# Attention with 64-wide heads: next group normalised and transposed at the end of the group before, modulation ahead of the exponentials, second value tiles ahead of the weighted values

## Chip, cores and metric

One core of one Trainium2 chip. The metric is the device time of one execution in microseconds (us). The engines are named as in the profile: PE (TensorE, the matrix engine), DVE (VectorE), ACT (ScalarE), POOL (GpSimd) and SP (SyncE, here the queue of DMA transfers).

## The reference, cut to what matters

Four conditioned layers run one after the other on 32 sequences of 128 tokens, 128 wide. The change lies in the attention of the fourth layer, which has 16 heads of width 64:

```python
mod = silu(c) @ W_mod + b_mod
sh_msa, sc_msa, g_msa, sh_mlp, sc_mlp, g_mlp = split(mod, 6, axis=-1)
h = layernorm(x) * (1.0 + sc_msa) + sh_msa
q, k, v = split(h @ W_qkv, 3, axis=-1)                # 128 -> 3 x 1024
attn = softmax(einsum('bqhd,bkhd->bhqk', q, k) * 64 ** -0.5)
out = einsum('bhqk,bkhd->bqhd', attn, v).reshape(Bq, Tq, 1024)
x = x + g_msa * (out @ W_out + b_out)
```

A feed-forward layer follows it. All of it is in float32, but for the bf16 copies of queries and keys that serve only to find the maxima of the softmax.

## The kernel before

The kernel runs the layers as stages with a barrier between them. The stage in question is `attention64` (L1469). It takes the sequences in 16 groups of two (`G3 = 2`); `g` counts groups, `n` sequences, `b` is the sequence in its group. Each engine has its own program, in an order written out by hand; semaphores tie them together. On each engine, group 0 is written out, a loop (`Fori`) of seven rounds does two groups a round, and the last group is written out again.

For one group:

- DVE normalises the two sequences into `xn` (`norm`, L1619), PE transposes them into the two banks `m_ps` (`transposed`, L1719), and ACT modulates them into `ht` (`modulate`, L1563).
- PE makes eight tiles of queries and keys (`project_qk`, L1725) and four tiles of values (`project_v`, L1736) from `ht`, in turn in the two banks `m_ps`. ACT copies each tile out (`evacuate`, L1571) and makes the bf16 copies of queries and keys (`high`, L1576).
- For the sequence to come, PE computes the scores from the bf16 copies, in two halves (`scores`, L1744). DVE finds the maxima of each half (`tops`, L1625), PE turns them (`turn_tops`, L1757), DVE copies them (`top_by_head`, L1633).
- PE computes the float32 scores by key with the maxima taken off, in two halves (`scores_by_key`, L1763), ACT takes the exponentials (`exps`, L1585), and PE sums them (`sums`, L1793).
- DVE takes the reciprocal of the sums (`invert`, L1646), SP spreads it over partitions by eight DMA transfers a sequence (L1537), PE multiplies exponentials with values, in two halves (`weighted`, L1781), and DVE divides (`divide`, L1637).
- One group later PE projects (`project_out`, L1804) into `num_ps`, the same bank that the weighted values use; DVE reads it, gates it and adds it to the tokens (`residual`, L1653), and takes statistics for the next stage (`stats`, L1663). POOL adds the gated bias to the tokens once `xn` is made (`bias`, L1544).

The bank pair `m_ps` has seven uses a group and bank (`USES = 7`): one by the transposes, four by queries and keys, two by values. Each use waits until ACT has read the one before. `num_ps`, `sum_ps`, `xn` and `ht` exist once.

On PE, the first sequence of a group goes (before the change): first half of the scores by key, the transposes of the next group, first half of the next sequence's scores, the query tiles, first half of the weighted values of the sequence before, second half of the scores, the key tiles, second half of the scores by key, second half of the weighted values, `turn_tops`, `sums`. The second sequence goes: first half of the scores by key, the first two value tiles, first half of the scores, `project_out` of the group before, second half of the scores, then

```python
if b == 1 and not first:
    pe.wait_ge(s.gated, g)
if before:
    weighted(n - 1, 1 - b, p_before, 0)
```

where `s.gated` says that DVE has read the projection; then the second two value tiles, second half of the scores by key, second half of the weighted values, `turn_tops`, `sums`. The transposes wait for `s.xn` and for ACT to have read both banks:

```python
pe.wait_ge(s.xn, u + 1)
for b in range(G3):
    pe.wait_ge(free[b], USES * u)
```

DVE's part of a second sequence ends with `divide`, the second half of `tops`, `stats`, `top_by_head`; the next group begins with `norm`, `divide` and `invert`.

Of the kernel before, what the change touches and what calls it, by code (L numbers as in the profile page):

```python
# [30 lines left out]
NG3 = NB // G3  # L31
# [57 lines left out]
def apart(engine):  # L89

    engine.nop(nofuse=True)  # L91
# [177 lines left out]
def prepare(nc, m, function):  # L269

    nc.scalar.activation(m.spare[:, m.spares:m.spares + 1], m.eps[:], function)
    m.spares += 1
# [1196 lines left out]
def attention64(nc, m, io):  # L1469
# [10 lines left out]
    with ExitStack() as ctx:  # L1480
# [78 lines left out]
        @block.scalar  # L1559
        def _(act):  # L1560
            deviation(nc, act, m, s, False, ACT.Exp)

            def modulate(u):  # L1563
                for b in range(G3):
                    act.wait_ge(s.xt, u * G3 + b + 1)
                    apart(act)
                    nc.scalar.activation(ht[:, T * b:T * (b + 1)], m_ps[b][:, 0:T], ACT.Identity,  # L1567
                                         scale=m.a3[:, bass.ds(u * G3 + b, 1)],
                                         bias=m.b3[:, bass.ds(u * G3 + b, 1)]).then_inc(free[b], 1)

            def evacuate(u, p, first, last):  # L1571
                for i in range(first, last):
                    act.wait_ge(s.filled, (2 * USES - G3) * u + i + 1)
                    nc.scalar.copy(tile_dst(p, i), m_ps[i % 2][:]).then_inc(free[i % 2], 1)  # L1574

            def high(u, p):  # L1576

                if not (isinstance(u, int) and u < 2):
                    act.wait_ge(s.s_mm, NQ * G3 * (u - 1))
                for i in range(2):  # L1580
                    for slot in range(2):
                        act.wait_ge(free[slot], USES * u + 3 + 2 * i)
                    nc.scalar.copy(qk_high[p][:, i, :, :], qk[p][:, i, :, :]).then_inc(s.high, 1)

            def exps(n, b, banks):  # L1585
                for c in banks:
                    act.wait_ge(s.t_mm, n * NQ + c + 1)
                    if not (isinstance(n, int) and n < 2):
                        act.wait_ge(s.o_mm, 2 * (n - 1))
                    nc.scalar.activation(probs[b][:, BANK * c:BANK * (c + 1)], t_ps[c % 2][:], ACT.Exp,  # L1590
                                         scale=SCALE64).then_inc(t_free[c % 2], 1)

            def step(g, p, more):
                for b in range(G3):
                    n = g * G3 + b
                    exps(n, b, (0,))
                    if more and b == 0:
                        modulate(g + 1)
                    exps(n, b, (1,))
                    if more:  # L1600
                        evacuate(g + 1, 1 - p, *((0, NJ) if b == 0 else (NJ, NJ + 2 * G3)))
                    exps(n, b, (2, 3))
                    if more and b == 0:
                        high(g + 1, 1 - p)

            modulate(0)
            evacuate(0, 0, 0, NJ + 2 * G3)
            step(0, 0, True)
            with act.Fori(0, NG3 // 2 - 1) as i:
                step(2 * i + 1, 1, True)  # L1610
                step(2 * i + 2, 0, True)
            step(NG3 - 1, 1, False)
            prepare(nc, m, ACT.Sqrt)

        @block.vector
        def _(dve):
            reciprocal_deviation(nc, dve, m, s, False)

            def norm(u):  # L1619
                dve.wait_ge(s.xt, u * G3)  # L1620
                for b in range(G3):
                    last = normed(nc, m, xn[:, b, :], m.x[:, bass.ds(u * G3 + b, 1), :], u * G3 + b, False)
                last.then_inc(s.xn, 1)
# [9 lines left out]
            def top_by_head(n, b):  # L1633
                dve.wait_ge(s.top_mm, n + 1)
                nc.vector.tensor_copy(top_t[b][:], t_ps[0][:, 0:T]).then_inc(s.top_t, 1)  # L1635
# [28 lines left out]
                dve.wait_ge(s.x, g + 1)  # L1664
                token_stats(nc, dve, bn, s.bn, s.stats, m.x, m.stats, g, G3)

            def step(g, more):
                for b in range(G3):
                    n, first = g * G3 + b, isinstance(g, int) and g == 0
                    follows = b == 0 or more  # L1670
                    if more and b == 0:
                        norm(g + 1)
                    if not first:
                        divide(n - 2, b, 1)
                    if b == 1 or not first:
                        invert(n - 1)
                    if follows:
                        tops(n + 1, 1 - b, 0)
                    if b == 1 and not first:
                        residual(g - 1)  # L1680
                    if b == 1 or not first:
                        divide(n - 1, 1 - b, 0)
                    if follows:
                        tops(n + 1, 1 - b, 1)
                    if b == 1 and not first:
                        stats(g - 1)
                    if follows:
                        top_by_head(n + 1, 1 - b)

            def first_high():  # L1690

                for i in range(NJ):
                    dve.wait_ge(free[i % 2], 2 + i // 2)
                    side, j = i // (NJ // 2), 2 * (i % (NJ // 2))
                    cast = nc.vector.tensor_copy(qk_high[0][:, side, j:j + 2, :], qk[0][:, side, j:j + 2, :])
                    if i % (NJ // 2) == NJ // 2 - 1:
                        cast.then_inc(s.high, 1)

            norm(0)
            first_high()  # L1700
            dve.wait_ge(s.clear, G3)
            for half in range(2):
                tops(0, 0, half)
            top_by_head(0, 0)
            step(0, True)
            with dve.Fori(0, NG3 // 2 - 1) as i:
                step(2 * i + 1, True)
                step(2 * i + 2, True)
            step(NG3 - 1, False)
            divide(NB - 2, 0, 1)  # L1710
            invert(NB - 1)
            divide(NB - 1, 1, 0)
# [5 lines left out]
        def _(pe):  # L1718
            def transposed(u):  # L1719
# [3 lines that stand above are left out]
                    nc.tensor.transpose(m_ps[b][:, 0:T], xn[:, b, :], m.ident[:]).then_inc(s.xt, 1)  # L1723
# [88 lines left out]
            q_tiles, k_tiles = range(NJ // 2), range(NJ // 2, NJ)  # L1812
            v_tiles = range(NJ, NJ + G3), range(NJ + G3, NJ + 2 * G3)

            def step(g, p, more):

                for b in range(G3):
                    n, first = g * G3 + b, isinstance(g, int) and g == 0
                    follows = b == 0 or more
                    p_before, before = p if b else 1 - p, b == 1 or not first  # L1820
                    scores_next = (n + 1, 1, g, p) if b == 0 else (n + 1, 0, g + 1, 1 - p)
                    scores_by_key(n, b, p, 0)
                    if more and b == 0:
                        transposed(g + 1)
                    if more and b == 1:
                        project_v(g + 1, v_tiles[0])
                    if follows:
                        scores(*scores_next, 0)
                    if more and b == 0:
                        project_qk(g + 1, q_tiles)  # L1830
                    if b == 1 and not first:
                        project_out(g - 1)
                    if b == 1 and follows:
                        scores(*scores_next, 1)
                    if b == 1 and not first:
                        pe.wait_ge(s.gated, g)
                    if before:
                        weighted(n - 1, 1 - b, p_before, 0)
                    if b == 0:
                        scores(*scores_next, 1)  # L1840
                    if more and b == 0:
                        project_qk(g + 1, k_tiles)
                    if more and b == 1:
                        project_v(g + 1, v_tiles[1])
                    scores_by_key(n, b, p, 1)
                    if before:
                        weighted(n - 1, 1 - b, p_before, 1)
                    if follows:
                        turn_tops(n + 1, 1 - b)
                    sums(n, b)  # L1850

            keep_running(nc, m, s_ps[0][:], 3)
            transposed(0)
# [4 lines left out]
            scores(0, 0, 0, 0, 1)  # L1858
            project_v(0, v_tiles[1])
            turn_tops(0, 0)  # L1860
            step(0, 0, True)
            with pe.Fori(0, NG3 // 2 - 1) as i:
                step(2 * i + 1, 1, True)
                step(2 * i + 2, 0, True)
            step(NG3 - 1, 1, False)
            for half in range(2):
                weighted(NB - 1, 1, 1, half)
            project_out(NG3 - 1)
# [120 lines left out]
```

## Time and profile before

| what | value |
|---|---|
| median of 3 runs | 1355.95 us (1355.78 to 1358.99) |
| the profiled execution's own time | 1355.46 us |
| its span in the profile | 1353.7 us |
| PE busy | 1183.3 us, 87% of the span |
| DVE, ACT, POOL busy | 790.0 us (58%), 631.7 us (47%), 286.3 us (21%) |
| barrier before the stage ends, first transposes of the stage | about 762 us, 767.43 us |
| last projection of the stage starts | 1272.47 us |

The span is what the profile sees of one execution; the execution's own time is a little longer. A line of the timeline gives the start of an instruction, or of several alike in a row, their length, the engine, the line of the kernel, the operation with output and input, how many they are, and in brackets how long the engine had been idle before and what ended that. The lengths of matmuls are modelled and overlap the next one's start, so times from start to start are the safer measure.

### The profile page before, as it was taken

What the parts mean: (1) busy time and instruction counts of PE and PEld (TensorE: products, weight loads), DVE (VectorE), ACT (ScalarE), POOL (GpSimd) and SP (SyncE); (2) the same over time, 40 slices, a digit from 0 to 9 for tenths busy, and PEclk for the clock granted to TensorE, in tenths of its full rate; (3) what the DMA queues carried; (4) which work ended last, traced back from release to release, by engine and by line L of the source; (5) the groups of instructions that cost most, each with busy time, mean ns of one, the idle gap of its engine ahead of it and who ended that gap; (6) DMA issues with size and microseconds to landing.
All of it is one profiled execution on the core that took longest, in us unless ns stands there. A gap on an engine that the chain in (4) does not pass through costs nothing. (4 is left out here: it accounts for less than half of the span.)

```text
span 1353.7 us, 35138 instructions
## 1 busy us (share of the span) xinstructions
PE 1183.3 (87%) x13914; PEld 818.9 (60%) x13914; DVE 790.0 (58%) x1575; ACT 631.7 (47%) x1081; POOL 286.3 (21%) x307
## 2 busy tenths in 40 slices
PE   5699898798789888799886689999999999999698
PEld 2356656566356666456675456666676666666466
DVE  6578888633267778545487645555555556555322
ACT  2144443353354544343377555455544545553163
POOL 6435432010334250011364300000000000000131
PEclk9899999999799999999999899999999999998899
DMA  7543443000444442000100201111111111111101
GB/s 260 120 95 88 102 101 74 2 1 0 108 95 96 109 108 62 1 1 0 63 2 1 124 17 36 41 34 31 31 39 39 31 31 31 40 37 32 32 24 39
DMA packets 41472, 73.72 MB, mean 54 GB/s; under 512 B 8144, under 2 KB 29072, under 8 KB 37776
## 3 DMA queue, kind: packets, MB, share of 16 engines
q1 hardware_dynamic: 40880, 71.17, 21.2%
q8 instruction: 82, 1.34, 0.4%
q10 hardware_dynamic: 480, 0.96, 0.2%
q14 instruction: 30, 0.25, 0.1%
HBM read 40.59 MB, written 14.73 MB: 41 GB/s over the span
## 5 line engine op out<-in xcount | busy, mean ns | idle before, releaser
L569 DVE TENSOR_REDUCE top<-att_s_ps 128x8 f32<-128x1024 f32 x128 | 156.2, 1220 | 66.9 <-PE att_s_ps L706 66.9
L1732 PE MATMUL att_m_ps<-att_ht,w 128*128 128x256 f32 x512 | 121.0, 390 | 13.1 <-ACT att_ht L1567 13.1
L489 ACT ACTIVATE att_probs<-att_t_ps,all_masked_cols 128x1024 f32<-128x1024 f32 x64 | 71.3, 1115 | 114.3 <-PE att_t_ps L733 114.3
L487 ACT ACTIVATE att_probs<-att_t_ps,all_masked_cols 128x1024 f32<-128x1024 f32 x64 | 71.3, 1115 | 104.8 <-PE att_t_ps L733 104.8
L1732 PEld LDWEIGHTS att_m_ps<-att_ht,w 128*128 128x128 f32 x512 | 89.3, 189 | 36.8 <-ACT att_ht L1567 14.2
L1590 ACT ACTIVATE att_probs<-att_t_ps 128x512 f32<-128x512 f32 x128 | 71.4, 599 | 85.0 <-PE att_t_ps L1776 85.0
L1651 DVE RECIPROCAL att_recip<-att_sum_ps 128x512 f32<-128x512 f32 x32 | 107.3, 3353 | 3.8 <-PE att_sum_ps L1800 1.7
L1574 ACT COPY att_qk<-att_m_ps 128x512 f32<-128x512 f32 x128 | 75.0, 586 | 68.6 <-PE att_m_ps L1732 68.6
L1772 PEld LDWEIGHTS att_t_ps<-att_qk 64*128 64x128 f32 x1024 | 78.8, 189 | 45.5 <-issue 29.6
L1550 POOL TENSOR_TENSOR tokens<-tokens,att_gated_bias 128x256 f32 (+1 forms) x16 | 11.7, 729 | 407.4 <-DVE att_xn L303 407.4
L1772 PE MATMUL att_t_ps<-att_qk 64*128 64x128 f32 x1024 | 96.5, 307 | 0.4 <-DVE att_top_t L1635 0.4
L1004 PE MATMUL mlp_out_ps<-w,mlp_hidden 128*128 128x128 f32 x768 | 89.2, 275 | 0.0
L1004 PEld LDWEIGHTS mlp_out_ps<-w,mlp_hidden 128*128 128x128 f32 x768 | 87.6, 192 | 1.4 <-issue 1.4
L1629 DVE TENSOR_REDUCE att_top<-att_s_ps 128x4 f32<-128x512 f32 x128 | 81.1, 676 | 11.7 <-PE att_s_ps L1752 11.7
L745 PE MATMUL att_o_ps<-att_probs,v_pad 128*32 128x128 f32 x2048 | 69.2, 275 | 20.6 <-issue 20.6
L1789 PE MATMUL att_num_ps<-att_probs,att_v 128*64 128x128 f32 x1024 | 71.8, 283 | 14.0 <-DVE att_ot L1641 8.0
L1641 DVE TENSOR_TENSOR att_ot<-att_num_ps,att_spread 128x512 f32<-128x512 f32 x64 | 44.0, 688 | 65.3 <-DMA att_spread<-att_recip 37.9
L752 PE MATMUL att_o_ps<-att_probs,ones 128*32 128x128 f32 x2048 | 82.0, 278 | 0.0
L1574 ACT COPY att_v<-att_m_ps 128x512 f32<-128x512 f32 x64 | 36.3, 601 | 95.0 <-PE att_m_ps L1741 95.0
L745 PEld LDWEIGHTS att_o_ps<-att_probs,v_pad 128*32 128x32 f32 x2048 | 52.9, 109 | 40.9 <-issue 25.4
L728 PE MATMUL att_t_ps<-q_stack,k_stack 64*128 64x128 bf16 x1024 | 73.5, 221 | 0.8 <-DVE att_top_t L575 0.8
L733 PE MATMUL att_t_ps<-att_top_t,pair_row 64*128 64x128 bf16 x1024 | 72.9, 220 | 0.0
(247 smaller groups left out, 2348.8 us busy)
## 6 DMA issues: line engine op xcount, KB each, us to landing
att_spread<-att_recip SPq DMA_DIRECT2D x256, 64.0 KB, 2.0
q_scratch<-att_q_parts SPq DMA_DIRECT2D x16, 384.0 KB, 3.2
k_scratch<-att_k_parts SPq DMA_DIRECT2D x16, 384.0 KB, 6.1
q_stack<-q_scratch SPq DMA_DIRECT2D x32, 192.0 KB
k_stack<-k_scratch SPq DMA_DIRECT2D x32, 192.0 KB
q_stack<-q_scratch SPq DMA_DIRECT2D x32, 128.0 KB
k_stack<-k_scratch SPq DMA_DIRECT2D x32, 128.0 KB
gates_l<-gate_scratch SPq DMA_DIRECT2D x1, 4096.0 KB, 12.0
```

The costliest lines, as they stand in the source:

```text
L569: nc.vector.tensor_reduce(top[n % 2][:].rearrange("p (r k) -> p r k", r=2)[:, :, QUAD * half:QUAD * (half + 1)], s_ps[:].rearrange("p (r h ...
L728: nc.tensor.matmul(t_ps[:, BANK * r + T * t:BANK * r + T * (t + 1)], k_stack[p][rows, j, T * b:T * (b + 1)], q_stack[p][rows, j, T * b:T * ...
L733: mm = nc.tensor.matmul(t_ps[:, BANK * r + T * t:BANK * r + T * (t + 1)], m.pair_row[rows, j, :], top_t[n % 2][rows, :], start=False, stop ...
L745: nc.tensor.matmul(o_ps[32 * c:32 * c + 32, 0:T], v_pad[n // G % 3][:, n % G, h, :], probs[n % 2][:, T * h:T * (h + 1)], start=t == 0, sto ...
L752: last = nc.tensor.matmul(o_ps[32 * c:32 * c + 32, T:2 * T], m.ones8[:, t, :], probs[n % 2][:, T * h:T * (h + 1)], start=t == 0, stop=t == ...
L1004: last = nc.tensor.matmul(out_ps[p][:, D * b:D * (b + 1)], hidden[p][:, j, T * b:T * (b + 1)], w[:, w2_at + D * j:w2_at + D * (j + 1)], st ...
L1574: nc.scalar.copy(tile_dst(p, i), m_ps[i % 2][:]).then_inc(free[i % 2], 1)
L1629: nc.vector.tensor_reduce(top[b][:, DH3 * (c % 2) + QUAD * (c // 2):][:, 0:QUAD], s_ps[c % 2][:].rearrange("p (h k) -> p h k", k=T), AX.X, ...
L1651: nc.vector.reciprocal(recip[:], sum_ps[:]).then_inc(s.recip, 1)
L1732: last = nc.tensor.matmul(m_ps[i % 2][:, C * k:C * (k + 1)], m.w3[:, at:at + 128], ht[:], start=True, stop=True)
L1772: nc.tensor.matmul(t_ps[slot][:, T * t:T * (t + 1)], qk[p][r, 1, j, at], qk[p][r, 0, j, at], start=True, stop=False)
L1789: last = nc.tensor.matmul(num_ps[rows[r], T * t:T * (t + 1)], v[p][:, b, DH3 * h:DH3 * (h + 1)], bank[:, T * t:T * (t + 1)], start=True, s ...
```

## The change

On DVE, two groups are normalised in front of the first step, and `norm(g + 2)` ends each step up to the last but two; before, `norm(g + 1)` began each step. On PE, `transposed(1)` stands in front of the first step, and `transposed(g + 2)` ends each such step, behind the second sequence's `sums`; before, `transposed(g + 1)` followed the first half of the scores by key. On ACT, `modulate(g + 1)` opens a step; before, it stood between the first and the second bank of exponentials. On PE, the second value tiles stand between the second half of the scores and the wait for `s.gated`; before, they followed the first half of the weighted values. The loops run six rounds, and the last three groups are written out.

```diff
 # ACT
             def step(g, p, more):
+                if more:
+                    modulate(g + 1)
                 for b in range(G3):
                     n = g * G3 + b
-                    exps(n, b, (0,))
-                    if more and b == 0:
-                        modulate(g + 1)
-                    exps(n, b, (1,))
+                    exps(n, b, (0, 1))
                     if more:
                         evacuate(g + 1, 1 - p, *((0, NJ) if b == 0 else (NJ, NJ + 2 * G3)))
 # DVE
-            def step(g, more):
+            def step(g, more, front):
                 for b in range(G3):
...
-                    if more and b == 0:
-                        norm(g + 1)
...
                     if follows:
                         top_by_head(n + 1, 1 - b)
+                    if front and b == 1:
+                        norm(g + 2)
...
             norm(0)
+            norm(1)
             first_high()
 # PE
-            def step(g, p, more):
+            def step(g, p, more, front):
...
                     scores_by_key(n, b, p, 0)
-                    if more and b == 0:
-                        transposed(g + 1)
...
                     if b == 1 and follows:
                         scores(*scores_next, 1)
+                    if more and b == 1:
+                        project_v(g + 1, v_tiles[1])
                     if b == 1 and not first:
                         pe.wait_ge(s.gated, g)
...
-                    if more and b == 1:
-                        project_v(g + 1, v_tiles[1])
...
                     sums(n, b)
+                    if front and b == 1:
+                        transposed(g + 2)
...
             turn_tops(0, 0)
-            step(0, 0, True)
-            with pe.Fori(0, NG3 // 2 - 1) as i:
-                step(2 * i + 1, 1, True)
-                step(2 * i + 2, 0, True)
-            step(NG3 - 1, 1, False)
+            transposed(1)
+            step(0, 0, True, True)
+            with pe.Fori(0, NG3 // 2 - 2) as i:
+                step(2 * i + 1, 1, True, True)
+                step(2 * i + 2, 0, True, True)
+            step(NG3 - 3, 1, True, True)
+            step(NG3 - 2, 0, True, False)
+            step(NG3 - 1, 1, False, False)
```

The loops of ACT and DVE change in the same way.

## Rows read from the trace of the kernel before

**Rows 1.** The waits of PE, 740 to 1270 us: who waited for whom; total us, times, longest us.
```profile
PE att_m_ps L1732 <- ACT att_ht L1567: 13.1, 16, 1.1
PE att_num_ps L1789 <- DVE att_ot L1641: 8.0, 3, 7.0
PE att_num_ps L1789 <- DVE att_gated L1656: 5.9, 15, 0.6
```

**Rows 2.** Timeline of PE, 980 to 1042 us: start us, length us, [idle before].
```profile
981.15 0.40 PE L1752 MATMUL att_s_ps<-att_qk_high 64*128 64x128 bf16 x8
981.48 3.84 PE L1808 MATMUL att_num_ps<-w,att_ot 128*128 128x128 f32 x32
985.25 0.40 PE L1752 MATMUL att_s_ps<-att_qk_high 64*128 64x128 bf16 x8
986.02 1.09 PE L1789 MATMUL att_num_ps<-att_probs,att_v 128*64 128x128 f32 x16 [0.37 <-DVE att_gated L1656]
987.04 1.98 PE L1741 MATMUL att_m_ps<-w,att_ht 128*128 128x512 f32 x4
988.96 0.49 PE L1772 MATMUL att_t_ps<-att_qk 64*128 64x128 f32 x4
...
990.43 1.09 PE L1789 MATMUL att_num_ps<-att_probs,att_v 128*64 128x128 f32 x16
991.46 0.33 PE L1761 MATMUL att_t_ps<-ident,att_top 128*128 128x128 f32 x1
991.72 1.06 PE L1800 MATMUL att_sum_ps<-att_probs,ones 128*32 128x512 f32 x8
992.71 0.49 PE L1772 MATMUL att_t_ps<-att_qk 64*128 64x128 f32 x4
...
994.19 0.44 PE L1723 MATMUL att_m_ps<-ident,att_xn 128*128 128x128 f32 x2
994.56 0.40 PE L1752 MATMUL att_s_ps<-att_qk_high 64*128 64x128 bf16 x8
995.77 3.77 PE L1732 MATMUL att_m_ps<-att_ht,w 128*128 128x256 f32 x16 [0.81 <-ACT att_ht L1567]
...
1012.03 3.84 PE L1808 MATMUL att_num_ps<-w,att_ot 128*128 128x128 f32 x32
```

**Rows 3.** Timeline of ACT in the same stretch.
```profile
990.53 1.09 ACT L1590 ACTIVATE att_probs<-att_t_ps 128x512 f32<-128x512 f32 x2 [0.88 <-PE att_t_ps L1776]
...
994.87 0.80 ACT L1567 ACTIVATE att_ht<-att_m_ps,mod_b,mod_a 128x128 f32<-128x128 f32 x2
```

**Rows 4.** Timeline of DVE in the same stretch.
```profile
987.26 0.69 DVE L1641 TENSOR_TENSOR att_ot<-att_num_ps,att_spread 128x512 f32<-128x512 f32 x1 [0.72 <-PE att_num_ps L1789]
987.86 1.28 DVE L1629 TENSOR_REDUCE att_top<-att_s_ps 128x4 f32<-128x512 f32 x2
...
990.08 0.17 DVE L318 COPY stats<-att_bn 128x4 f32 x1 [0.19 <-DVE att_bn L315]
991.83 0.29 DVE L1635 CAST att_top_t<-att_t_ps 128x128 bf16<-128x128 f32 x1 [1.58 <-PE att_t_ps L1761]
992.57 0.62 DVE L303 TENSOR_SCALAR att_xn<-tokens,stats,rstd 128x128 f32 x2 [0.45 <-issue]
...
1022.39 0.29 DVE L1635 CAST att_top_t<-att_t_ps 128x128 bf16<-128x128 f32 x1 [1.57 <-PE att_t_ps L1761]
1022.74 0.62 DVE L303 TENSOR_SCALAR att_xn<-tokens,stats,rstd 128x128 f32 x2
```

**Rows 5.** The waits of DVE, 780 to 1256 us.
```profile
DVE att_xn L303 <- issue: 2.9, 7, 0.5
```

**Rows 6.** Timeline of ACT and PE at the start of the stage.
```profile
782.12 0.59 ACT L1574 COPY att_v<-att_m_ps 128x512 f32<-128x512 f32 x1 [0.27 <-PE att_m_ps L1741]
...
782.58 0.49 PE L1772 MATMUL att_t_ps<-att_qk 64*128 64x128 f32 x4 [0.38 <-DVE att_top_t L1635]
```

**Rows 7.** DMA queues of the page: packets, MB, share of 16 engines' span.
```profile
q8 instruction: 82, 1.34, 0.4%
```

More of the change, by code:

```diff
@@ L1608, in _ @@
             step(0, 0, True)
-            with act.Fori(0, NG3 // 2 - 1) as i:
+            with act.Fori(0, NG3 // 2 - 2) as i:
                 step(2 * i + 1, 1, True)
                 step(2 * i + 2, 0, True)
+            step(NG3 - 3, 1, True)
+            step(NG3 - 2, 0, True)
             step(NG3 - 1, 1, False)
@@ L1704, in _ @@
             top_by_head(0, 0)
[L1705 to L1709, printed above, removed]
+            step(0, True, True)
+            with dve.Fori(0, NG3 // 2 - 2) as i:
+                step(2 * i + 1, True, True)
+                step(2 * i + 2, True, True)
+            step(NG3 - 3, True, True)
+            step(NG3 - 2, True, False)
+            step(NG3 - 1, False, False)
             divide(NB - 2, 0, 1)
```

## Prediction

> **What bounds the kernel now.** I read three views: who waits for whom on TensorE (PE), then the timelines of PE, ScalarE (ACT) and VectorE (DVE) over one group, then the rows for what a loop's branch or a page of instructions could cost.
>
> In the 64-wide-head stage PE sets the pace, and three of its waits count [rows 1]. From one output projection (L1808) to the next, that is one group of two sequences, pass 1012.03 − 981.48 = 30.55 us, and PE stands still in only two places of it [rows 2]. First, the products for queries and keys (L1732) wait for `ht`, which ACT makes from the transposed tokens: 16 times, 13.1 us, the first of them 1.1 us before the first group [rows 1]. Second, the weighted values (L1789) wait for DVE to read the projection out of the same bank `num_ps`: 15 times, 5.9 us, the last 0.6 us in the last group. The third row of PE's waits (three times, 7.0 of 8.0 us at once) says that in all other sequences the weighted values never waited for a division on DVE [rows 1].
>
> Measured from start to start the holes are a little larger than the idle column says, since it counts a matmul's modelled tail. Eight score matmuls last 981.48 − 981.15 = 0.33 us. So the first hole is 995.77 − (994.56 + 0.33) = 0.88 us and the second 986.02 − (985.25 + 0.33) = 0.44 us [rows 2]. At most 15 × 0.88 + 14 × 0.44 = 13.2 + 6.2 = 19.4 us can go; by the idle column alone (13.1 − 1.1) + (5.9 − 0.6) = 17.3 us.
>
> **Part one: transposes and modulation earlier.** The pair of transposes (L1723, 0.37 us start to start) moves from behind the first half of the next group's scores by key (994.19) to the end of the group before, behind the sums [rows 2]. The work on PE stays the same. ACT then modulates before it takes exponentials, not between the first two. At the group's end ACT is free from 990.53 + 1.09 = 991.62, and the modulation takes 0.80 us [rows 3]. Call T the start of the transposes. In the trace the modulation starts 994.87 − 994.19 = 0.68 us behind it, with an exponential in between, so `ht` stands at T + 1.48 at the latest [rows 2, 3]. PE meanwhile does transposes (0.37), half the scores by key (994.19 − 992.71 = 1.48) and eight scores (0.33), and asks for `ht` at T + 2.18 [rows 2]. The wait of 0.88 us goes with 0.7 us to spare, in all 15 groups: **13.2 us**. The exponentials don't suffer: their first bank is full at T + 1.85, when ACT has finished modulating. No DMA is moved. On POOL the bias addition waits for `xn` and follows it as before; the residual that needs it comes a whole group later.
>
> **Part two: second value tiles in front.** The four matmuls of the second value tiles (988.96 − 987.04 = 1.92 us [rows 2]) go between the second scores and the wait for the projection's reader. PE resumed 0.44 us after the scores before; now 1.92 us of other work covers that. Their slots in `m_ps` are free, since ACT copied the first value tiles during the projection. In 14 groups (the last has no next values): **6.2 us**.
>
> **What is late next.** Part two puts the weighted values, and all on DVE that hangs on them, 1.92 − 0.44 = 1.48 us later against the projection, while part one makes PE wait at the group's end for DVE's normalisation. Both meet there. Counted from the projection's start, with start-to-start times [rows 2]: scores 3.77, value tiles 4.10, weighted values 6.02, scores by key 7.04 (1.47 long), second weighted values 8.51 (1.03), turning of the maxima 9.54 (0.26), sums 9.80 (0.99), so PE wants to transpose at 10.79.
>
> DVE divides 987.26 − 986.02 = 1.24 us after the weighted values start: 7.26. Its maxima start 0.60 us later and end at 7.86 + 1.28 = 9.14, still 0.40 us before PE turns them. The statistics end 2.39 us after the maxima start (990.25 − 987.86): 10.25. Only then can DVE copy the turned maxima, which lay ready at 9.54 + 0.37 = 9.91. Normalisation starts 0.35 us after that copy (1022.39 to 1022.74) and takes 0.62 us, to 11.22 [rows 4]. PE sees it about 0.08 us later. So a **new wait** of about 11.30 − 10.79 = 0.5 us stands in front of the transposes; if DVE starts each instruction 0.09 us before the other's end, as it does behind the division (987.26 + 0.69 against 987.86), it is 0.35. I take 0.45, with ends 0.35 and 0.55. It comes 13 times; the first group has no statistics, and I give it 0.2 us: 13 × 0.45 + 0.2 = **6.1 us back**.
>
> Behind the waiting transposes stand the next group's scores by key and, through them, ACT's exponentials; all shift together with PE and are not late otherwise. DVE's division and reciprocal behind the normalisation keep their place, since the old normalisation stood there too.
>
> **The loop's branch.** Until now PE went round the loop behind the sums; the trace shows no hole there (991.72 to 992.71), so a branch costs at most the 0.99 us that covered it. Afterwards only the two transposes (0.37 us) lie behind the new wait. DVE shows a price: from copy to normalisation 992.57 − 991.83 = 0.74 us with the branch between, 0.35 without [rows 4], seven times, once in each of the seven rounds [rows 5]. On PE that leaves between nothing and 0.99 − 0.37 = 0.62 us open; by DVE's row, the nearest, 0.74 − 0.37 = 0.37, of which I take 0.3 as the address work of DVE is in it. The changed loop has six rounds: 6 × 0.3 = **1.8 us back**, ends 0 and 3.7.
>
> **The ends of the stage.** At the start PE transposes the second group behind the last value copy (782.12 + 0.59 = 782.71), then goes on at about 783.05 where it went on at 782.58, and saves the 0.37 us later [rows 6]: 0.1 us back. In the last but one group, what is gained before DVE's reciprocal is partly lost to it: 0.2 us back. The second normalisation of the prologue, and two groups now written out behind the loop, cost nothing that PE waits for; their cover is PE's own queue, which runs straight on.
>
> **Sum.** 13.2 + 6.2 − 6.1 − 1.8 − 0.1 − 0.2 = 11.2 us. The profiled execution took 1355.46 us, so 1344.3; the median of the runs shown is 0.49 us above it, so I predict **1344.7 us**, 0.8% less. Ends: with 0.35 us waits and free branches the gain is 19.4 − 4.8 − 0.3 = 14.3 (1341.6); with 0.55 us and full branches 19.4 − 7.4 − 3.7 − 0.3 = 8.0 (1347.9).
>
> **A rule against the change.** The queue that loads instructions moved 82 packets, which took 0.4% of 16 engines' span, 0.004 × 16 × 1353.7 / 82 = about 1.06 us each [rows 7]. The Trainium skill, page "Runtime: NRT & Kernel Launch", section "Instruction fetch mechanics", says that a taken branch whose target lies outside the window held makes the sequencer fetch from memory before it goes on. No row here shows such a load at a branch; by that rule each round could pay one once the cover is thin.
>
> **The rivals.**
> A: a load of instructions at each round, 1.06 us less the transposes' 0.37 = 0.69 us, six times 4.1 instead of 1.8 us: gain 8.9, 1347.0 us. For it: the old cover of 0.99 us would nearly have hidden it. Against: DVE's branch shows no such microsecond. 8%.
> B: the new wait takes all of what the two old ones gave. DVE's chain is a string of small steps without slack behind the statistics; with the wait at 1.1 us instead of 0.45 the gain is 11.2 − 13 × 0.65 = 2.7 us: 1353.2. Against it: it needs 0.6 us more than the rows add up to. 9%.
> C, slower: the maxima, not the statistics, come too late. If DVE's division doesn't follow the weighted values promptly, PE waits twice, at the turning and at the transposes. It decides from a wait of 0.88 + 0.44 = 1.32 us a group on; if all 1.92 us of the value tiles come back as waiting, 13 × 0.6 = 8 us are added: about 1364. Against it: the margin of 0.40 us at the turning. 5%.
> D: no wait at all, as DVE overlaps more: 19.4 − 0.3 − 1.8 = 17.3, 1338.7 us. For it: idle DVE time just before. 6%.
> My sum: 72%.
>
> **Numbers.** A measurement of this kernel can tell about 0.3%, 4.1 us: faster means under 1351.9, slower above 1360.0. Faster: the sum, A and D, 86%, less a little for what I don't see: 0.84. Same: B and the sum's far tail, 0.10. Slower: C, 0.06. The range from 1339.5 to 1351 holds the sum's ends, A, and some of the unknown on both sides, and leaves out C, D and most of B.
>
> **What would show it.** Right: the wait for `ht` is left once, before the first group; the wait for the projection's reader once, in the last; a new wait of 0.35 to 0.55 us before L1723's transposes, 14 times, released by DVE's normalisation; a group every 29.7 us; a hole of some 0.3 us behind the transposes in every second group. Wrong: a group of 30.5 us or more, PE waiting at the turning of the maxima, or at the scores for their high parts.

## The result and the profile after

The changed kernel takes 1344.32 us (median of 4 runs, 1339.86 to 1346.13), the kernel before 1356.41 us in the same measurement. The ratio is 0.9902 with a 95% interval from 0.9875 to 0.9930: 12.1 us, 0.9%, faster. The forecast was 1344.7 us.

The waits of PE in the 64-wide-head stage of the changed kernel (who waited for whom: total us, times, longest us). Line numbers have moved by a few; L1727 is the pair of transposes, L1776 the scores by key, L1736 the query and key products, L1793 the weighted values:

```profile
PE att_m_ps L1727 <- DVE att_xn L303: 5.4, 12, 0.5
...
PE att_t_ps L1776 <- issue: 1.4, 5, 0.3
...
PE att_m_ps L1736 <- ACT att_ht L1567: 1.1, 1, 1.1
...
PE att_num_ps L1793 <- DVE att_gated L1657: 0.6, 1, 0.6
```

The entries of [rows 1] for `ht` and for the projection's reader are down to one occurrence each, the one in front of the first group and the one in the last. (The entry for the division, `att_ot`, stays: 9.0 us in two waits, 7.2 of it in one at the end of the stage.) In their place stand 12 waits of 0.45 us in front of the transposes and five holes of 0.29 us without a releaser behind them.

The timeline of PE, two groups (start us, length us, idle before):

```profile
984.29 1.06 PE L1804 MATMUL att_sum_ps<-att_probs,ones 128*32 128x512 f32 x8
985.80 0.43 PE L1727 MATMUL att_m_ps<-ident,att_xn 128*128 128x128 f32 x2 [0.44 <-DVE att_xn L303]
986.51 0.49 PE L1776 MATMUL att_t_ps<-att_qk 64*128 64x128 f32 x4 [0.29 <-issue]
...
988.21 3.80 PE L1736 MATMUL att_m_ps<-att_ht,w 128*128 128x256 f32 x16
...
1004.50 3.84 PE L1812 MATMUL att_num_ps<-w,att_ot 128*128 128x128 f32 x32
1008.27 0.40 PE L1756 MATMUL att_s_ps<-att_qk_high 64*128 64x128 bf16 x8
1008.60 1.98 PE L1745 MATMUL att_m_ps<-w,att_ht 128*128 128x512 f32 x4
1010.52 1.09 PE L1793 MATMUL att_num_ps<-att_probs,att_v 128*64 128x128 f32 x16
...
1014.30 1.06 PE L1804 MATMUL att_sum_ps<-att_probs,ones 128*32 128x512 f32 x8
1015.81 0.43 PE L1727 MATMUL att_m_ps<-ident,att_xn 128*128 128x128 f32 x2 [0.45 <-DVE att_xn L303]
1016.18 0.49 PE L1776 MATMUL att_t_ps<-att_qk 64*128 64x128 f32 x4
...
1017.55 0.39 PE L1756 MATMUL att_s_ps<-att_qk_high 64*128 64x128 bf16 x8
...
1034.17 3.84 PE L1812 MATMUL att_num_ps<-w,att_ot 128*128 128x128 f32 x32
```

From the projection's start (1004.50) PE goes through the second scores and the second value tiles into the weighted values without a stop; the 0.44 us of [rows 2] are covered. The query products start at 988.21, right behind the scores; the 0.88 us are gone too. The sums start at 1014.30, the transposes could start 0.99 us later at 1015.29 and start at 1015.81: from start to start the wait costs 0.52 us, where the idle column, which counts from the end of a modelled matmul, has 0.45. Behind the first pair of transposes the loop goes round: the scores by key start 986.51 − 985.80 = 0.71 us after them, behind the second pair 0.37 us; so the hole costs 0.34 us. A group lasts 1034.17 − 1004.50 = 29.67 us where the loop doesn't go round, and 30.01 us in the next group, where it does, against 30.55.

The timeline of DVE in the same stretch:

```profile
986.02 0.69 DVE L1642 TENSOR_TENSOR att_ot<-att_num_ps,att_spread 128x512 f32<-128x512 f32 x1 [0.36 <-issue]
...
1011.75 0.69 DVE L1642 TENSOR_TENSOR att_ot<-att_num_ps,att_spread 128x512 f32<-128x512 f32 x1 [2.16 <-PE att_num_ps L1793]
1012.36 1.28 DVE L1630 TENSOR_REDUCE att_top<-att_s_ps 128x4 f32<-128x512 f32 x2
...
1014.57 0.17 DVE L318 COPY stats<-att_bn 128x4 f32 x1 [0.19 <-DVE att_bn L315]
1014.69 0.29 DVE L1636 CAST att_top_t<-att_t_ps 128x128 bf16<-128x128 f32 x1
1015.05 0.62 DVE L303 TENSOR_SCALAR att_xn<-tokens,stats,rstd 128x128 f32 x2
```

Here is the chain that makes the new wait: division, maxima, the copy of the statistics, at once the copy of the turned maxima (no idle in front of it: it had been ready), and the normalisation, which ends at 1015.05 + 0.62 = 1015.67; PE resumes 0.14 us later. With the branch, DVE's next division has 0.36 us of idle time in front of it, which nobody waits for.

The two profiled executions lie 15.5 us apart in their spans (1353.7 and 1338.2), more than the medians: the changed kernel's is the fastest of its four. So I measured the stage from the first transposes to the third projection from the end. Before:

```profile
767.43 0.52 PE L1723 MATMUL att_m_ps<-ident,att_xn 128*128 128x128 f32 x2
...
1225.91 3.84 PE L1808 MATMUL att_num_ps<-w,att_ot 128*128 128x128 f32 x32
```

After:

```profile
766.01 0.38 PE L1727 MATMUL att_m_ps<-ident,att_xn 128*128 128x128 f32 x2
...
1212.34 3.84 PE L1812 MATMUL att_num_ps<-w,att_ot 128*128 128x128 f32 x32
```

That is 458.48 and 446.33 us: **12.15 us** less, what the forecast's sum gives up to that point (13.2 + 13 × 0.44 − 6.1 − 1.8 − 0.1 = 10.9) and 1.2 more. The rest of the 15.5 us lies outside this stretch. Some 1.7 us of it lie between that projection and the last one (1272.47 before, 1257.17 after), of which the forecast has 0.2. The first transposes already came 1.42 us earlier, 767.43 against 766.01, before anything that the change touches on PE. The busy times of the engines over the 6 us from 762, with the granted clock as the third value from the end, show part of why. Before:

```profile
762.00:768.00 6.00, 5.77 (x8) 2.31 (x8) 0.96 (x3) 1.86 (x4) 0.35 (x2) 0.53 0.82 350
```

After:

```profile
762.00:768.00 6.00, 4.95 (x11) 2.16 (x10) 1.55 (x5) 2.27 (x4) 0.00 (x0) 0.72 0.92 355
```

The granted clock was 0.53 of full speed before, which is almost all of the time at the lower level of 1.2 GHz, and 0.72 after, a mix of that and 2.4 GHz; in both, PE had stood idle for 4.5 us at the barrier ahead of it. That is not the change's: the version with the early normalisation below, whose PE program is the changed kernel's, had 0.51 there in its profile.

### The profile page after: what moved, and what is told of

The parts are those of the page before. It is cut to its first block and busy times, and to the rows that moved or that the text cites. A ratio compares the mean times of both kernels' runs of the same rounds, so it can differ in the third digit from the quotient of the medians.

```text
span 1338.2 us, 34989 instructions
## 1 busy us (share of the span) xinstructions
PE 1178.2 (88%) x13914; PEld 817.2 (61%) x13914; DVE 788.3 (59%) x1575; ACT 632.7 (47%) x1081; POOL 286.5 (21%) x307
## 3 DMA queue, kind: packets, MB, share of 16 engines
q1 hardware_dynamic: 40880, 71.17, 21.4%
## 5 line engine op out<-in xcount | busy, mean ns | idle before, releaser
L1736 PE MATMUL att_m_ps<-att_ht,w 128*128 128x256 f32 x512 | 121.4, 390 | 1.1 <-ACT att_ht L1567 1.1
L1736 PEld LDWEIGHTS att_m_ps<-att_ht,w 128*128 128x128 f32 x512 | 89.3, 189 | 24.1 <-ACT att_qk L1574 7.0
L1776 PE MATMUL att_t_ps<-att_qk 64*128 64x128 f32 x1024 | 96.2, 306 | 1.4 <-issue 1.4
L1776 PEld LDWEIGHTS att_t_ps<-att_qk 64*128 64x128 f32 x1024 | 79.2, 188 | 28.3 <-DVE att_top_t L1636 13.4
L1793 PE MATMUL att_num_ps<-att_probs,att_v 128*64 128x128 f32 x1024 | 70.9, 281 | 9.6 <-DVE att_ot L1642 9.0
L1793 PEld LDWEIGHTS att_num_ps<-att_probs,att_v 128*64 128x64 f32 x1024 | 55.4, 138 | 31.9 <-issue 31.0
```

The source lines that it names most:

```text
L1736: last = nc.tensor.matmul(m_ps[i % 2][:, C * k:C * (k + 1)], m.w3[:, at:at + 128], ht[:], start=True, stop=True)
L1776: nc.tensor.matmul(t_ps[slot][:, T * t:T * (t + 1)], qk[p][r, 1, j, at], qk[p][r, 0, j, at], start=True, stop=False)
L1793: last = nc.tensor.matmul(num_ps[rows[r], T * t:T * (t + 1)], v[p][:, b, DH3 * h:DH3 * (h + 1)], bank[:, T * t:T * (t + 1)], start=True, s ...
```

## The experiments

All ratios are to the kernel before, on the same chip, with 95% intervals. The runs of one kernel spread by 2 to 6 us here, so differences of 2 us between variants are read from the traces, not from the times.

**Each part alone.** First the value tiles alone:

```diff
+                    if more and b == 1:
+                        project_v(g + 1, v_tiles[1])
                     if b == 1 and not first:
                         pe.wait_ge(s.gated, g)
...
-                    if more and b == 1:
-                        project_v(g + 1, v_tiles[1])
```

> Part two alone: the second value tiles in front of the weighted values, all else as before. Theory 'chain' (the new wait in front of the transposes comes only where both parts meet: the weighted values later and the transposes earlier): the 14 waits of 0.44 us for the projection's reader go, and DVE's later normalisation still ends (11.2 us behind the projection's start, 11.6 with the loop's branch) before the old place of the transposes (10.79 + 1.48 = 12.3 us), so nothing is given back: 6.0 us less than before, ratio 0.9956. The wait for ht stays 15 x 0.8 us. Rival 'one part carries it all' (part two is hidden anyway): no change, ratio 1.000.

Measured: 1348.19 us, ratio 0.9948 (0.9935 to 0.9961), 6.9 us faster than the 1355.13 us before. PE's waits:

```profile
PE att_m_ps L1732 <- ACT att_ht L1567: 13.1, 16, 1.1
...
PE att_num_ps L1789 <- DVE att_gated L1656: 0.6, 1, 0.6
```

The projection's wait is left in the last group only, the wait for `ht` is as before, and there is no entry for the normalisation at all. So part two alone gives nothing back, and the rival falls.

Then the transposes and the modulation alone, with the second value tiles back in their old place:

```diff
-                    if more and b == 1:
-                        project_v(g + 1, v_tiles[1])
                     if b == 1 and not first:
                         pe.wait_ge(s.gated, g)
...
                     if more and b == 0:
                         project_qk(g + 1, k_tiles)
+                    if more and b == 1:
+                        project_v(g + 1, v_tiles[1])
```

> Part one alone: transposes and modulation earlier, the second value tiles in their old place. Theory 'chain': the waits for ht go (13.2 us); the division on DVE is not delayed, the statistics end 0.0 us too late for nobody, and the normalisation is late only by its own length: new wait 0.17 instead of 0.45 us a group (13 x 0.17 = 2.2 us), branch 1.5 us, ends 0.2 us: 9.3 us less than before, ratio 0.9931; the two parts alone add up to 15.3 us, 3.2 more than together. Rival 'independent' (the new wait belongs to the place of the transposes alone, whatever the value tiles do): the wait stays 0.45 us, 12.1 - 6.0 = 6.1 us less than before, ratio 0.9955.

Measured: 1345.23 us, ratio 0.9931 (0.9915 to 0.9948), 9.9 us faster. PE's waits:

```profile
PE att_num_ps L1793 <- DVE att_gated L1657: 5.7, 15, 0.6
...
PE att_m_ps L1727 <- DVE att_xn L303: 1.9, 12, 0.2
```

The new wait is there, but only 1.9 us in 12 times, 0.16 us each instead of 0.45. So the two parts do not add up: 6.9 + 9.9 = 16.8 us alone, 12.1 together. The value tiles delay DVE's chain, and the transposes lay the delay open. The interval (0.9915 to 0.9948) takes in the rival's 0.9955 no longer, and the list of waits decides it.

**The statistics out of the chain.** On DVE, behind the normalisation:

```diff
-                    if b == 1 and not first:
-                        stats(g - 1)
                     if follows:
                         top_by_head(n + 1, 1 - b)
                     if front and b == 1:
                         norm(g + 2)
+                    if b == 1 and not first:
+                        stats(g - 1)
```

> The changed kernel with the statistics of a group behind the normalisation on DVE, not in front of the copy of the maxima. Theory 'chain': the copy starts 9.9 instead of 10.25 us behind the projection's start, so the wait in front of the transposes falls from 0.45 to about 0.15 us: 13 x 0.3 = 3.9 us less than the changed kernel, some 16 us less than before, ratio 0.988. Rival 'independent' (the normalisation is simply too close behind the copy of the maxima): wait and time as in the changed kernel, ratio 0.991. A danger to either: the statistics (1.1 us) now delay the reciprocal and the next maxima; these had 0.7 us to spare at the second scores, and a wait there would show in the list of PE's waits.

Measured: 1341.07 us, ratio 0.9891 (0.9877 to 0.9906). The time is between the two expectations; the waits are not:

```profile
PE att_m_ps L1727 <- DVE att_xn L303: 1.9, 12, 0.2
```

On DVE the copy of the maxima no longer follows the statistics; it has idle time in front of it and waits for PE's turning:

```profile
987.52 0.29 DVE L1636 CAST att_top_t<-att_t_ps 128x128 bf16<-128x128 f32 x1 [0.77 <-PE att_t_ps L1765]
987.88 0.63 DVE L303 TENSOR_SCALAR att_xn<-tokens,stats,rstd 128x128 f32 x2
```

The wait is 0.16 us, as in the kernel with the old value tiles. What is left of it is the chain turning, copy, normalisation itself. So the rival falls by the waits; the time hardly tells. The danger did not come in the middle of the stage: PE's waits show nothing new there.

**The normalisation early.** Half a group earlier, behind the maxima of the group's first sequence; `xn` is free from the end of the step before on:

```diff
                     if follows:
                         tops(n + 1, 1 - b, 1)
+                    if front and b == 0:
+                        norm(g + 2)
...
-                    if front and b == 1:
-                        norm(g + 2)
```

> The changed kernel with the normalisation half a group earlier on DVE: behind the maxima of the first sequence, where DVE stood idle for 4 us, not behind the copy of the maxima at the group's end. Theory 'chain': no wait is left in front of the transposes (13 x 0.45 us), and since PE's sequencer then runs ahead to the loop's branch, the hole of 0.29 us behind them goes as well (5 times): 7.2 us less than the changed kernel, 19.2 less than before, ratio 0.986, a group every 29.2 us. Rival 'the branch pays a load of instructions': the wait goes and five holes of 0.3 us or more stay: 5.8 us less than the changed kernel, ratio 0.987. Rival 'something else is late next' (the maxima, the exponentials): a new entry in PE's waits and a gain under 4 us on the changed kernel.

Measured: 1333.73 us, ratio 0.9842 (0.9829 to 0.9855), 21.4 us faster than before. This version beats both kernels. The timeline of DVE:

```profile
993.69 0.60 DVE L303 TENSOR_SCALAR att_xn<-tokens,stats,rstd 128x128 f32 x2
997.68 0.29 DVE L1636 CAST att_top_t<-att_t_ps 128x128 bf16<-128x128 f32 x1 [3.39 <-PE att_t_ps L1765]
```

and of PE, with a loop's branch behind the transposes at 983.93:

```profile
982.93 1.07 PE L1804 MATMUL att_sum_ps<-att_probs,ones 128*32 128x512 f32 x8
983.93 0.44 PE L1727 MATMUL att_m_ps<-ident,att_xn 128*128 128x128 f32 x2
984.30 0.49 PE L1776 MATMUL att_t_ps<-att_qk 64*128 64x128 f32 x4
...
1002.28 3.84 PE L1812 MATMUL att_num_ps<-w,att_ot 128*128 128x128 f32 x32
...
1031.43 3.84 PE L1812 MATMUL att_num_ps<-w,att_ot 128*128 128x128 f32 x32
```

The transposes follow the sums without a stop (983.93 − 982.93 = 1.00 us), the scores by key follow the transposes after 0.37 us though the loop goes round there, and a group lasts 29.15 us. That is 0.52 us less than in the changed kernel, PE's work without a hole. Both the wait and the five holes are gone, with one cause taken away, and so are the holes that the rival of a load at each branch was to leave. A load of 1.06 us could still hide here behind the sums and the transposes (1.00 + 0.37 us); the packet counts below speak against that too. The time is 2.2 us better than my 19.2, just outside the interval. Counted from start to start, as above, 12 × 0.52 + 5 × 0.34 = 7.9 us go and not 7.2; the other 1.5 us I cannot tell from the spread of the runs.

**The hole behind the transposes.** On one chip, the changed kernel again as an anchor, and with PE's loop written out.

> The changed kernel itself once more, on the chip of the next three, as their anchor. Both theories: 12 us less than before, ratio 0.991, as in the first measurement; in the trace twelve or thirteen waits of 0.45 us in front of the transposes and five holes of 0.29 us behind them.

Measured: 1343.95 us, ratio 0.9911 (0.9894 to 0.9927); again twelve waits, 5.4 us, and five holes, 1.4 us.

```diff
-            with pe.Fori(0, NG3 // 2 - 2) as i:
+            for i in range(NG3 // 2 - 2):
                 step(2 * i + 1, 1, True, True)
                 step(2 * i + 2, 0, True, True)
```

> The changed kernel with PE's loop written out, so that PE takes no branch; the other engines keep theirs. Theory 'thin cover' (the hole of 0.29 us behind the transposes is PE's branch, laid open by the wait in front of them): the five holes go, the waits of 0.45 us stay: 1.4 us less than the changed kernel, hardly more than a measurement can tell, but plain in the trace. Rival 'the hole belongs to the transposes' (or to the wait itself): it stays, in five or in twelve places. Rival 'instructions arrive too late when written out': new idle times with no releaser in the list of PE's waits, and a slower kernel.

Measured: 1341.68 us, ratio 0.9895 (0.9878 to 0.9911), which the time alone does not tell from the anchor. PE's waits and timeline:

```profile
PE att_m_ps L1727 <- DVE att_xn L303: 4.4, 12, 0.4
```

```profile
1013.20 1.07 PE L1804 MATMUL att_sum_ps<-att_probs,ones 128*32 128x512 f32 x8
1014.63 0.44 PE L1727 MATMUL att_m_ps<-ident,att_xn 128*128 128x128 f32 x2 [0.37 <-DVE att_xn L303]
```

The entry of five holes is gone from the list; the cover was too thin for the branch. The holes' length does not hang on the wait in front of them: the entry reads 1.4 us in five holes also with waits of 0.16 us (the transposes alone, the statistics behind), and with waits of up to 1.37 us (one division later, below). Not expected: the wait itself fell from 0.45 to 0.37 us in all twelve places, also where no branch had been. The queue that loads instructions moved 110 packets here and 87 in the changed kernel. So the loop's rounds do not load their body anew, as else the counts would be alike.

**ACT's order.** The changed kernel with the modulation behind the first bank of exponentials:

```diff
-                if more:
-                    modulate(g + 1)
                 for b in range(G3):
                     n = g * G3 + b
-                    exps(n, b, (0, 1))
+                    exps(n, b, (0,))
+                    if more and b == 0:
+                        modulate(g + 1)
+                    exps(n, b, (1,))
```

> The changed kernel with ACT's old order: the modulation behind the first bank of exponentials. Theory: the transposes' earlier place alone is worth nothing, since the first bank is full only 1.85 us behind their start; the modulation then starts at about 2.5 and ends at 3.4 us, when PE has asked for ht at 2.18: a wait of 1.2 us in each of 15 groups, 18 us more than the changed kernel, ratio 1.005 to before. Rival 'the earlier transposes are what counts': no change against the changed kernel, ratio 0.991.

Measured: 1360.48 us, ratio 1.0037 (1.0024 to 1.0050), slower than before. PE's waits:

```profile
PE att_m_ps L1737 <- ACT att_ht L1567: 19.9, 16, 1.3
PE att_m_ps L1728 <- DVE att_xn L303: 5.4, 12, 0.5
```

The wait for `ht` is back, 1.25 us each, longer than the 0.88 before: transposing early without modulating early loses. The list shows 18.8 us more of it in 15 groups, as expected; the time rose by 16.5 us over the anchor.

**One instruction of delay on DVE.** The normalisation behind the division that opens the next step:

```diff
                     if not first:
                         divide(n - 2, b, 1)
+                    if more and b == 0 and not first:
+                        norm(g + 1)
...
-                    if front and b == 1:
-                        norm(g + 2)
```

> The changed kernel with the normalisation one instruction later on DVE, behind the division that opens the next step. Theory: DVE's delay at this place is paid one for one by PE: the wait in front of the transposes grows by the division (0.61 us) where no branch lies between, and by division and branch (0.61 + 0.39) where one does: 7 x 1.1 + 6 x 1.5 = 16.7 us of waiting instead of 5.4, 11 us more than the changed kernel, ratio 0.9995 to before, all of the gain lost. Rival 'DVE has room' (PE's wait is set by something else that ends at the same time): less than 4 us more.

Measured: 1353.67 us, ratio 0.9986 (0.9973 to 0.9998): nearly all of the gain lost, 9.7 us over the anchor. PE's waits, and the transposes with and without a branch of DVE in front of them:

```profile
PE att_m_ps L1727 <- DVE att_xn L303: 14.4, 14, 1.4
```

```profile
993.37 0.43 PE L1727 MATMUL att_m_ps<-ident,att_xn 128*128 128x128 f32 x2 [1.37 <-DVE att_xn L303]
...
1023.83 0.43 PE L1727 MATMUL att_m_ps<-ident,att_xn 128*128 128x128 f32 x2 [0.89 <-DVE att_xn L303]
```

The wait rose from 5.4 to 14.4 us, 9.0 us, and the time by 9.7. It is 0.89 without and 1.37 us with the branch, 0.1 to 0.2 us less than I had added up; the direction and the one-for-one price stand.

**The arithmetic of the loop.** In the changed kernel the last pair of transposes belongs to a group that is written out, and there it did not wait. DVE there:

```profile
1193.13 0.28 DVE L1636 CAST att_top_t<-att_t_ps 128x128 bf16<-128x128 f32 x1
1193.33 0.59 DVE L303 TENSOR_SCALAR att_xn<-tokens,stats,rstd 128x128 f32<-128x128 f32 x2
```

and PE, where the transposes follow the sums after 1.02 us:

```profile
1192.96 1.07 PE L1804 MATMUL att_sum_ps<-att_probs,ones 128*32 128x512 f32 x8
1193.98 0.44 PE L1727 MATMUL att_m_ps<-ident,att_xn 128*128 128x128 f32 x2
```

The normalisation starts 0.20 us behind the copy, not 0.36 as in the loop, and PE follows its end in 0.06, not 0.14 us. (These 0.08 us are what the wait lost when PE's loop alone was written out.) So PE's and DVE's loops were both written out:

```diff
-            with dve.Fori(0, NG3 // 2 - 2) as i:
+            for i in range(NG3 // 2 - 2):
                 step(2 * i + 1, True, True)
                 step(2 * i + 2, True, True)
...
-            with pe.Fori(0, NG3 // 2 - 2) as i:
+            for i in range(NG3 // 2 - 2):
                 step(2 * i + 1, 1, True, True)
                 step(2 * i + 2, 0, True, True)
```

> The changed kernel with the loops of PE and DVE both written out, ACT's and POOL's kept. Theory 'loop arithmetic': in the last group with a transpose, which is written out in the changed kernel already, there was no wait in front of the transposes; the normalisation started 0.20 instead of 0.36 us behind the copy of the maxima, and PE followed it in 0.06 instead of 0.14 us. So most of the wait of 0.45 us in the loop is the arithmetic for addresses and waits that follow the loop's counter: with both written out the wait falls to at most 0.1 us in all groups, and the holes of the branch go: 5 to 6.5 us less than the changed kernel, ratio 0.987. Rival 'the last group is special' (the end of the loops gives DVE a lead there): the wait stays at 0.36 us as with PE alone written out, ratio 0.9895.

Measured: 1337.49 us against 1355.69, ratio 0.9854 (0.9835 to 0.9874): 18.2 us faster, 6.1 more than the changed kernel's 12.1, and the rival's 0.9895 lies outside. PE's waits, then DVE and PE in the middle of the stage:

```profile
PE att_m_ps L1727 <- DVE att_xn L303: 0.3, 1, 0.3
```

```profile
1015.01 0.28 DVE L1636 CAST att_top_t<-att_t_ps 128x128 bf16<-128x128 f32 x1
1015.21 0.59 DVE L303 TENSOR_SCALAR att_xn<-tokens,stats,rstd 128x128 f32<-128x128 f32 x2
```

```profile
1014.84 1.06 PE L1804 MATMUL att_sum_ps<-att_probs,ones 128*32 128x512 f32 x8
1015.86 0.44 PE L1727 MATMUL att_m_ps<-ident,att_xn 128*128 128x128 f32 x2
```

One wait of 0.3 us is left. In the middle DVE starts the normalisation 0.20 us behind the copy, and PE's transposes start 1.02 us behind the sums' start, as if next to nothing had been waited for: the sums alone take 0.99 us [rows 2]. The page of each profile counts the instructions that ran: 34989 in the changed kernel, 34706 with PE's loop written out, 34387 with DVE's too, with the same matmuls and the same work on DVE. So each loop ran some 300 instructions that the written-out steps do without.

## Why the prediction was right, and where it was not

**The waits for `ht` and for the projection's reader.** Right in place, and nearly in size (see the sum): both left one occurrence each, and each part alone took away its own entry and nothing else's. What part one needed, and the forecast only touched, is the order on ACT: without it the wait grows to 1.25 us.

**The new wait.** Right in place, releaser and, in the loop, in size, because the value tiles delay DVE's chain while the transposes move ahead of it. The prediction let PE transpose 11.30 us behind the projection's start; it did at 1015.81 − 1004.50 = 11.31. That is a wait of 0.52 us from start to start, within the ends 0.35 and 0.55, and 0.45 in the idle column. The two parts alone and the statistics moved away each confirm it from another side. The count was wrong: 12 times, not 13 times and 0.2 us in the first group. The first group, without statistics, has none, and neither has the last, which is written out. From start to start 12 × 0.52 = 6.2 us went, so that the 6.1 us of the sum came out by luck: a count too high and a price too low. I had read the 0.35 us between copy and normalisation [rows 4] as the engine's own pace; it is 0.20 us, and the loop adds the rest.

**The branch.** Right in kind: a hole behind the transposes, taken away by writing out PE's loop, and also by a normalisation early enough that PE does not wait in front of them. Its size, 0.29 us in the idle column and 0.34 from start to start, is near the 0.3 taken from DVE's row. It comes five times, not six: at the first entry of the loop no wait stood in front of the transposes, and no hole behind them. From start to start that is 1.7 us, near the 1.8 of the sum, again with one error against the other.

**The rivals.** A, a load at each round, would have left 0.69 us a hole; 0.34 stands in the trace from start to start. The Trainium skill ("Runtime: NRT & Kernel Launch", "Instruction fetch mechanics") has a taken branch fetch when its target lies outside the window held; here the instruction queue moved 87 packets with PE's loop and 110 with it written out, so the rounds did not fetch their body anew, and the rule's case did not arise. B and C, a wait of 1.1 us or of the whole 1.92, did not come; the run with one more division in front shows how near they lie, as 0.45 to 0.9 us more of wait took 9.7 of the 12 us back. D, no wait, is what the early normalisation made.

**The sum.** 11.2 us forecast, 12.1 measured by the medians; in the stretch of the two traces 10.9 forecast and 12.15 measured. The wait and the branch together took what the forecast gave them (6.2 + 1.7 against 6.1 + 1.8 us). What it missed lies in its sentence that the work on PE stays the same. A group in which PE never stops lasts 29.15 us (the early normalisation), so that before the change a group spent 30.55 − 29.15 = 1.40 us more than that, not 0.88 + 0.44 = 1.32. The 0.08 us come with the order: half the scores by key took 1.48 us from start to start in front of the transposes [rows 2] and take 1017.55 − 1016.18 = 1.37 behind them; the query products, with no hole in front, give some 0.03 us of it back. Over the 13 groups between the first and the last projection of the stretch that is 1.0 of the missing 1.2 us. Why the order shortens them no run shows.

## What to carry to other kernels

When an engine that sets the pace has two holes, moving work into each may push both delays onto one place of another engine. So follow that engine's chain to the new meeting point, instruction by instruction from start to start, before adding the two gains. When a producer is moved ahead, put it where its engine is idle and its inputs are ready, not as the last link of a chain that is already late: half a group earlier, the same normalisation cost nothing. A wait just in front of a loop's branch lays the branch open too.

## What the runs showed that I had not expected

A loop has a price where a chain is tight, beside its branch. In the loop, the normalisation on DVE started 0.36 us behind the instruction before it, and 0.20 us when written out; a wait of PE ended 0.14 us after the releasing instruction, and 0.06 us after it when written out. From the start of the weighted values to the transposes the chain took 1015.81 − 1010.52 = 5.29 us in the loops and 4.80 written out; these two steps are half of the 0.49 us, smaller ones along the chain the rest. That was nearly all of the wait. The likely reason is the arithmetic for addresses and wait values that follow the loop's counter, which the 300 instructions fit; only loop against written out was run, so this reason is not shown by itself. Where nothing waits the price is covered: with the early normalisation, which keeps all loops, a group takes 29.15 us, with the loops written out 29.16.
